# First group's norm chain two to three steps apart in the last head, first loads behind the sixth group's stores, latent stage without loops

## What was changed

Three things are changed. (1) The latent stage's loops over pairs of groups are written out on all engines, and the steps that looked one or two groups ahead are left out where there is no such group; with the loops, the last two groups ran moments, normalise and rstd for a ninth and tenth group, which wrapped round to the first two, and a turn of a ninth. (2) SyncE issues the first loads of queries, keys and values behind the stores of the sixth group, not of the fourth, and a wait that goes with them is dropped. (3) In the last head the steps of the first group's chain are spread: project, cut and attention moments at step 28 (29, 33 and 29 before), rstd and normalise at 31 (29), the residual and the second moments at 33 (30 and 32), the second rstd and normalise at 35 (32), the turn and its copies at 37 (36), the second group's turn at 39 (38). On VectorE the cut's instructions are issued ahead of the other parts of their step.

```diff
@@ -370,24 +370,21 @@
                 load_x(sp, 1)
                 for n, s in (("s1", s1), ("s2", s2), ("sh1", sh1), ("sh2", sh2), ("s3", s3)):
                     sp.dma_start(W[n][:, :], s).then_inc(ffn_loaded, 16)
-                for e in range(BATCH):
-                    with sp.Fori(e * QG // 2, (e + 1) * QG // 2) as i:
-                        for u in range(2):
-                            tok = ds(sp.snap((2 * i + u) * GT), GT)
-                            tiles = ds(sp.snap((2 * i + u) * TPG), TPG)
-                            sp.wait_ge(lo_ready, 3 * (2 * i + u + 2))
-                            for c in range(KV):
-                                sp.dma_start(q_dram[0, c * P:(c + 1) * P, tok], qh[u][:, c, :].bitcast(F32))\
-                                  .then_inc(stored[u], 16)
-                            sp.dma_start(k_dram[0, :, tok], kh[u][:, :].bitcast(F32)).then_inc(stored[u], 16)
-                            sp.dma_start(k_dram[1, :, tok], kl[u][:, :].bitcast(F32)).then_inc(stored[u], 16)
-                            sp.wait_ge(v_ready, 2 * i + u + 1)
-                            sp.dma_start(v_dram[:, :, tiles, :], vp[u][:, :, :, :]).then_inc(stored[u], 16)
-                    if e == 0:
+                for j in range(GROUPS):
+                    u = j % 2
+                    tok = slice(j * GT, (j + 1) * GT)
+                    sp.wait_ge(lo_ready, 3 * (j + 2))
+                    for c in range(KV):
+                        sp.dma_start(q_dram[0, c * P:(c + 1) * P, tok], qh[u][:, c, :].bitcast(F32))\
+                          .then_inc(stored[u], 16)
+                    sp.dma_start(k_dram[0, :, tok], kh[u][:, :].bitcast(F32)).then_inc(stored[u], 16)
+                    sp.dma_start(k_dram[1, :, tok], kl[u][:, :].bitcast(F32)).then_inc(stored[u], 16)
+                    sp.wait_ge(v_ready, j + 1)
+                    sp.dma_start(v_dram[:, :, j * TPG:(j + 1) * TPG, :], vp[u][:, :, :, :]).then_inc(stored[u], 16)
+                    if j == QG + 1:
 
                         for u in range(2):
                             sp.wait_ge(stored[u], STORES * 16 * (QG // 2 + 1))
-                        sp.wait_ge(lo_ready, 3 * (QG + 1))
                         load_qk(sp, A, q_dram, k_dram, 0, 0)
                         load_v(sp, A, v_dram, 0, 0)
                 sp.wait_ge(ffn_loaded, 16 * 5)
@@ -426,10 +423,11 @@
 
                 rstd_of(0, 0)
                 rstd_of(1, 1)
-                with pool.Fori(0, GROUPS // 2) as i:
+                for i in range(GROUPS // 2):
                     for u in range(2):
                         j = 2 * i + u
-                        rstd_of(j + 2, u)
+                        if j + 2 < GROUPS:
+                            rstd_of(j + 2, u)
 
                         pool.wait_ge(vf_ready, 1 + j + 1)
                         v = vf[u][:, :, :, :]
@@ -452,13 +450,14 @@
                     act.activation(xnT[u][:, :], psT[u][:, :], ACT.Copy).then_inc(xnT_ready, 1)
 
                 xnT_out(0, 0)
-                with act.Fori(0, GROUPS // 2) as i:
+                for i in range(GROUPS // 2):
                     for u in range(2):
                         j = 2 * i + u
                         act.wait_ge(stored[u], STORES * 16 * (i + 1))
                         act.wait_ge(proj_ready, 4 * j + 1)
                         act.activation(kh[u][:, :], psK[0:KV * LAT, :], ACT.Copy).then_inc(hi_ready, 1)
-                        xnT_out(j + 1, 1 - u)
+                        if j + 1 < GROUPS:
+                            xnT_out(j + 1, 1 - u)
                         for c in range(KV):
                             act.wait_ge(proj_ready, 4 * j + 2 + c)
                             act.activation(qh[u][:, c, :], psQ[c][:, :], ACT.Copy).then_inc(hi_ready, 1)
@@ -518,10 +517,11 @@
                 for j in range(2):
                     normalise(j, j)
                 dve.wait_ge(x_loaded[1], 16)
-                with dve.Fori(0, GROUPS // 2) as i:
+                for i in range(GROUPS // 2):
                     for u in range(2):
                         j = 2 * i + u
-                        moments(j + 2, u)
+                        if j + 2 < GROUPS:
+                            moments(j + 2, u)
                         dve.wait_ge(hi_ready, 3 * j + 1)
                         dve.tensor_tensor(kl[u][:, :], psK[0:KV * LAT, :], kh[u][:, :].bitcast(F32), ALU.subtract)\
                            .then_inc(lo_ready, 1)
@@ -529,7 +529,7 @@
                             dve.wait_ge(hi_ready, 3 * j + 2 + c)
                             dve.tensor_tensor(A["ql"][c][:, ds(j * GT, GT)], psQ[c][:, :], qh[u][:, c, :].bitcast(F32),
                                               ALU.subtract).then_inc(lo_ready, 1)
-                            if c == 0:
+                            if c == 0 and j + 2 < GROUPS:
                                 dve.wait_ge(t_ready, j + 1)
                                 normalise(j + 2, u)
 
@@ -556,7 +556,7 @@
                     last.then_inc(t_ready, 1)
 
                 turn(0, 0)
-                with pe.Fori(0, GROUPS // 2) as i:
+                for i in range(GROUPS // 2):
                     for u in range(2):
                         j = 2 * i + u
                         pe.wait_ge(xnT_ready, j + 1)
@@ -564,7 +564,8 @@
                         pe.wait_ge(lo_ready, 3 * j + 1)
                         pe.matmul(psK[0:KV * LAT, :], wkd_sb[:, :], xnT[u][:, :], start=True, stop=True)\
                           .then_inc(proj_ready, 1)
-                        turn(j + 1, 1 - u)
+                        if j + 1 < GROUPS:
+                            turn(j + 1, 1 - u)
                         for c in range(KV):
                             pe.wait_ge(lo_ready, 3 * j + 2 + c)
                             pe.matmul(psQ[c][:, :], q_w[:, c, :], xnT[u][:, :], start=True, stop=True)\
@@ -590,8 +591,9 @@
 
 
 NEXT = {name: STEP for STEP, names in {
-    27: ("y_turn", "y_out"), 29: ("project", "attention_moments", "attention_rstd", "attention_normalise"),
-    30: ("add_attention",), 32: ("x1_moments", "x1_rstd", "x1_normalise"), 33: ("cut",), 36: ("n_turn", "n_out", "n_low"), 38: ("y_turn_1", "y_out_1"),
+    27: ("y_turn", "y_out"), 28: ("project", "cut", "attention_moments"), 31: ("attention_rstd", "attention_normalise"),
+    33: ("add_attention", "x1_moments"), 35: ("x1_rstd", "x1_normalise"), 37: ("n_turn", "n_out", "n_low"),
+    39: ("y_turn_1", "y_out_1"),
 }.items() for name in names}
 
 
@@ -935,6 +937,15 @@
                         if p == TAIL:
                             job = ended(p - 1)
                             weigh_sum(job, h)
+                        if last and p == NEXT["cut"]:
+
+                            dve.wait_ge(cut_noted, HEADS)
+                            dve.tensor_scalar(W["w_cut"][:, :], W["w_cut"][:, :], 0.0, None, ALU.not_equal)\
+                               .then_inc(cut_noted, 1)
+                            dve.wait_ge(cut_noted, HEADS + 1)
+                            dve.reduce_max(F.cut[:, :], W["w_cut"][:, :], AX.X).then_inc(F.cut_found, 1)
+                            dve.wait_ge(F.cut_counted, 1)
+                            dve.tensor_copy(F.cut_count[0:1, 0:1], s_max[2][0:1, 0:1]).then_inc(F.cut_known, 1)
                         if last and p == NEXT["attention_moments"]:
                             F.attention_moments(dve, 0, s_max[0])
                         if last and p == NEXT["attention_normalise"]:
@@ -945,15 +956,6 @@
                             F.x1_normalise(dve, 0)
                         if last and p == NEXT["n_low"]:
                             F.n_low(dve, 0, s_max[1])
-                        if last and p == NEXT["cut"]:
-
-                            dve.wait_ge(cut_noted, HEADS)
-                            dve.tensor_scalar(W["w_cut"][:, :], W["w_cut"][:, :], 0.0, None, ALU.not_equal)\
-                               .then_inc(cut_noted, 1)
-                            dve.wait_ge(cut_noted, HEADS + 1)
-                            dve.reduce_max(F.cut[:, :], W["w_cut"][:, :], AX.X).then_inc(F.cut_found, 1)
-                            dve.wait_ge(F.cut_counted, 1)
-                            dve.tensor_copy(F.cut_count[0:1, 0:1], s_max[2][0:1, 0:1]).then_inc(F.cut_known, 1)
                         if p == STEPS // 2:
 
                             dve.wait_ge(w_lo_ready, h + 1)
```

## The computation

```python
def _layernorm(x, axis=-1, eps=1e-05):
    m = jnp.mean(x, axis=axis, keepdims=True)
    v = jnp.var(x, axis=axis, keepdims=True)
    return (x - m) / jnp.sqrt(v + eps)
...
    def _L0_attn_ref(x, wq, wk_down, wv_down, wk_up, wv_up, wo):
...
        scale = HEAD_DIM ** (-0.5)
        q = (x @ wq).reshape(Bq, Tq, N_KV, N_REP, HEAD_DIM)
        k_lat = (x @ wk_down).reshape(Bq, Tq, N_KV, D_LAT)
        v_lat = (x @ wv_down).reshape(Bq, Tq, N_KV, D_LAT)
        k = jnp.einsum('bkhl,ld->bkhd', k_lat, wk_up)
        v = jnp.einsum('bkhl,ld->bkhd', v_lat, wv_up)
        scores = jnp.einsum('bqhrd,bkhd->bhrqk', q, k) * scale
        causal = jnp.tril(jnp.ones((Tq, Tq), dtype=bool))
        scores = jnp.where(causal, scores, jnp.finfo(scores.dtype).min)
        probs = jax.nn.softmax(scores, axis=-1)
        y = jnp.einsum('bhrqk,bkhd->bqhrd', probs, v)
        y = y.reshape(Bq, Tq, N_HEADS * HEAD_DIM)
        return y @ wo
...
            return jnp.einsum('bsi,oi->bso', x, w) * s
        h = jax.nn.silu(_tlin(x, w1_w, w1_s)) * _tlin(x, w2_w, w2_s)
        h = jax.nn.gelu(_tlin(h, h1_w, h1_s), approximate=False)
        h = jax.nn.gelu(_tlin(h, h2_w, h2_s), approximate=False)
        return _tlin(h, w3_w, w3_s)
    x = L0_attn_x
    x = x + _layernorm(_L0_attn_ref(_layernorm(x, axis=-1), ...), axis=-1)
    x = x + _layernorm(_L0_ffn_ref(_layernorm(x, axis=-1), ...), axis=-1)
    return x
```

## Baseline

| | |
|---|---|
| time, median of 3 runs | 893.94 us (893.29 to 894.26) |
| profiled execution, its own time | 891.19 us |
| profiled execution, span | 889.1 us |
| granted TensorE clock, mean of the span | 0.971 |
| TensorE matmul busy | 835.7 us (94%) |
| VectorE busy | 642.3 us (72%) |
| ScalarE busy | 553.9 us (62%) |
| GpSimd busy | 654.1 us (74%) |

### One profiled run, no edit

One profiled execution on the slowest core, in us unless ns is written; L12 is line 12 of the kernel. 1 busy time (PEld: TensorE's weight loads), 2 busy tenths in 40 slices (PEclk: granted clock), 3 DMA queues, 4 the chain that ended last, 5 costly groups with the idle time before them and its releaser, 6 DMA issues. The chain is left out here.

```text
span 889.1 us, 13763 instructions
## 1 busy us (share of the span) xinstructions
PE 835.7 (94%) x4474; PEld 601.2 (68%) x4474; DVE 642.3 (72%) x1728; ACT 553.9 (62%) x1005; POOL 654.1 (74%) x504
## 2 busy tenths in 40 slices
PE   5857999999999999999999999999978999999995
PEld 4434767677677677676767767767656788787764
DVE  7957677777777777777777777777754778777765
ACT  2531666666666666666665666666545777777874
POOL 3630989899898898999989989889962344443332
PEclk9975999999999999999999999999998999999998
DMA  5578230420303303133042130331001010100000
GB/s 149 178 223 279 78 90 1 107 66 24 91 22 85 90 18 90 32 75 90 1 106 58 33 91 17 90 80 59 1 1 48 24 36 12 36 25 13 13 13 25
DMA packets 25204, 57.11 MB, mean 64 GB/s; under 512 B 4656, under 2 KB 13872, under 8 KB 21808
## 3 DMA queue, kind: packets, MB, share of 16 engines
q1 hardware_dynamic: 25136, 56.25, 23.4%
HBM read 37.32 MB, written 14.20 MB: 58 GB/s over the span
## 5 line engine op out<-in xcount | busy, mean ns | idle before, releaser
L743 POOL TENSOR_TENSOR rest<-prob 128x896 f16<-128x896 f32 (+2 forms) x315 | 504.8, 1633 | 60.7 <-ACT prob L844 60.7
L844 ACT ACTIVATE prob<-s_t 128x512 f32<-128x512 f32 (+1 forms) x576 | 303.3, 575 | 184.3 <-PE s_t L1001 99.8
L891 DVE TENSOR_REDUCE mpart<-s_max 128x1 f32<-128x512 f32 x384 | 261.2, 690 | 105.9 <-PE s_max L987 102.3
L987 PE MATMUL s_max<-ks,qs 96*128 96x512 f32 (+3 forms) x640 | 281.9, 449 | 5.0 <-DVEq L879 4.9
L1042 PE MATMUL acc<-prob,vs 128*99 128x512 bf16 (+3 forms) x640 | 225.1, 357 | 5.3 <-DVE rest L743 3.1
L1044 PE MATMUL acc<-rest,vs 128*99 128x512 f16 (+3 forms) x640 | 215.1, 347 | 0.0
L1001 PE MATMUL s_t<-qs,ks 128*128 128x512 f32 (+3 forms) x640 | 202.0, 389 | 0.0
L887 DVE CUSTOM_DVE_ANT_0 s_max<-s_max,mask_q 128x128 f32<-128x128 f32 (+3 forms) x256 | 125.9, 497 | 32.2 <-PE s_max L987 30.9
L987 PEld LDWEIGHTS s_max<-ks,qs 96*128 96x128 f32 x640 | 124.6, 196 | 29.3 <-issue 5.0
L1001 PEld LDWEIGHTS s_t<-qs,ks 128*128 128x128 f32 x640 | 121.6, 195 | 10.0 <-ACT prob L844 0.4
L1042 PEld LDWEIGHTS acc<-prob,vs 128*99 128x99 bf16 x640 | 80.3, 126 | 46.5 <-issue 12.1
(11 more groups left out here) (147 smaller groups left out, 960.5 us busy)
## 6 DMA issues: line engine op xcount, KB each, us to landing
ks<-k_parts SPq DMA_DIRECT2D x48, 256.0 KB, 6.3
qs<-q_parts SPq DMA_DIRECT2D x46, 256.0 KB, 4.1
vs<-v_parts SPq DMA_DIRECT2D x16, 396.0 KB, 5.0
q_parts<-qh SPq DMA_DIRECT2D x16, 256.0 KB, 2.2
q_parts<-ql SPq DMA_DIRECT2D x2, 2048.0 KB, 14.7
ql<-y_lat SPq DMA_DIRECT2D x8, 512.0 KB, 3.0
ffn_w_raw<-in_ffn_w SPq DMA_DIRECT2D x8, 352.0 KB, 3.0
out<-f_res SPq DMA_DIRECT2D x7, 256.0 KB, 2.3
```

The source lines that it names most:

```text
L743: eng.tensor_tensor(rest[n][:, 0:width], prob[n][:, 0:width], prob[n][:, :].bitcast(BF16)[:, 1::2][:, 0:width], ALU.subtract).then_inc(don ...
L844: act.activation(prob[k % NP_BUF][:, at:at + width], s_t[n % ST_BANKS][:, 0:width], ACT.Exp, scale=ESCALE).then_inc(exp_done, 1)
L891: dve.reduce_max(found, scores, AX.X).then_inc(max_done, 1)
L987: pe.matmul(bank[:, 0:width], qs[e][0:SROWS, q:q + P], ks[e][0:SROWS, c * GT:c * GT + width], start=True, stop=True).then_inc(smax_ready, 1)
```

## On the chip

The edit saved 1.7% of the run time.

The kernel takes 878.78 us (median of 4 runs, 877.82 to 881.50) against 894.1 us before; the ratio is 0.9832 with a 95% interval of 0.9806 to 0.9859, so 15.3 us less. The profiled execution took 877.89 us with a span of 876.1 us; that is 13.0 us less than the 889.1 us of before.

The account below looks back on a forecast made before the run. The prediction took the cycle of store buffers through SyncE to bound the latent stage, and TensorE's two waits to cost the last head 6.0 us. 893.9 - 8.5 - 2.5 = 882.9 us, forecast as 883.0 us, range 879.5 to 887.0.

Parts of the forecast that it names:

- the 2.5 us put on the last head: Last head: moving the cut to step 28 removes TensorE's second wait, similar stalls remain; 2.5 of 6.0 us gained.
- The fifth group's stores queue behind the first loads, and moving the loads saves 8.5 us.: Latent stage: the seventh group's 10.10 us wait falls to the usual 1.64 us, so attention starts 8.5 us earlier.
- The last two groups' stores, delayed by the issuing of the loads, hold up nothing but the end of SyncE's list; attention begins near 63 us and the loads have landed by then.: Latent stage's end: 4.0 us of load issuing delays only SyncE's list; loads issued from about 51 us land before attention, near 63.
- The strongest case for a slower time: Loads land some 8 us after the latent stage, and the norm chain blocks VectorE's rests 3 us more: 897 us; slower 0.03.
- The missing steps of the ninth and tenth groups, and TensorE not falling idle, give 3 to 5 us back.: Latent stage: leaving out these steps and keeping TensorE busy returns an estimated 3 to 5 us against the delayed last stores.
- The sum: Whole kernel: 893.9 - 8.5 - 2.5 = 882.9 us, from the latent stage and the last head.

## Review

### Why the prediction was right in its places and wrong in its size

The forecast was 883.0 us (879.5 to 887.0), faster with a chance of 0.94. The kernel got faster, at 878.78 us against 894.1 us, which is 0.7 us below the range. The main cause of the gain is the place of the first loads: with them alone behind the sixth group's stores, and nothing else changed, the kernel took 884.76 us against 892.51 us, half of the whole gain, and attention began 7.9 us sooner. The second cause is the last head, where the first group's norm chain was spread and the cut (the test of the feed-forward's weights, whose result TensorE waits for) moved to an earlier step: its part alone took 887.47 us against 892.51 us. The step of the forecast that failed is the 2.5 us put on the last head, which gave about twice as much.

- *The fifth group's stores queue behind the first loads, and moving the loads saves 8.5 us.* Right in its mechanism. ScalarE's copy of the seventh group waited 10.10 us for these stores before and 1.37 us after; with the loads moved and the loops kept it waited 1.71 us. Attention began 7.65 us sooner by the two traces; over all traces its start is at 71.41 to 72.74 us with this stage as before (three) and at 63.33 to 65.11 us with the loads moved (four), 8.5 us between the medians. The Trainium skill ("DMA: Bandwidth & Descriptors", "Queues, rings and completion order") says that each DMA engine consumes a ring's descriptors in order; the traces agree as far as they go: SyncE issued the fifth group's last store at 51.08 us behind the loads and it released ScalarE at 57.04 us, and with the loads moved the two times were 46.67 and 49.20 us.
- *The last two groups' stores, delayed by the issuing of the loads, hold up nothing but the end of SyncE's list; attention begins near 63 us and the loads have landed by then.* Right, at 63.76 us, but by little. The first scores start 1.0 us behind the issue of SyncE's last store, before (70.41 to 71.41 us), in the change (62.76 to 63.76 us) and with the loads alone moved (62.53 to 63.53 us); in all eight traces it is 0.99 to 1.03 us. So SyncE's list of loads and stores ends the stage now, and not the loads' landing: the key loads, issued by 56.0 us, landed within 7.0 us and so at least 0.7 us ahead of the first scores, and the value load landed near 63.8 us, long before its first reader at 83.2 us. The strongest case for a slower time, that attention would wait for the late loads, did not come.
- *The missing steps of the ninth and tenth groups, and TensorE not falling idle, give 3 to 5 us back.* Wrong as a reason for the start of attention, which did not need it: with the loads moved it began at 63.53 us with the loops and at 63.33 us without, since SyncE's list hides these steps. TensorE did fall idle, for 7.12 us ahead of attention. By time, though, the written-out loops are worth some 2 us: alone they took 890.13 us against 892.24 us (1.3 to 3.0 us less), with attention 1.0 us sooner, and on top of the moved loads 882.23 us against 884.76 us. The forecast had no term for that, and where they save the rest isn't shown.
- *The last head gives 2.5 us of the two stalls' 6.0 us.* This is the term that was mis-sized: it gave 4.7 us by the trace, and 5.0 us (2.9 to 6.7) when it was timed alone. The forecast took part of the idle time and left out what the stalls do to the work behind them. In before TensorE worked for 4.0 us at a granted clock of 0.57 and for 3.0 us at 0.53 behind the two stalls; with the shorter waits of the change, at most 1.86 us, the clock stayed at 1.00. Filling the stalls of before with useless products kept the clock at 1.00 and shortened the last head by 1.3 us, from 34.96 to 33.67 us; the stretch behind the first stall won nothing, because TensorE then waited for the cut, whose time VectorE and GpSimd set: in all five traces with the old order it came 21.61 to 21.65 us behind ScalarE's copy ahead of the chain, whatever the clock was. The change's last head, at the same full clock, took 30.24 us, 3.4 us less again. So the 2.5 us should have been some 3.4 us of waiting and 1.3 us of clock. With the cut alone put back to step 33, TensorE waited 5.18 us and then ran 3.1 us at 0.50, and the last head was 2.6 us longer than in the change; of these about 1.5 us, by estimate, are the half clock (3.1 us of work that takes half as long at full clock). The other 2.1 us came with the wider spacing of the norm chain. The Trainium skill ("TensorE: Matmul & The Clock Gate", "HAM oscillation — how this bites in real kernels") tells of a loop whose products start cold after each wait for a load. These traces agree for the waits of 2.91 to 5.18 us and show none of it behind waits of 1.86 us and less; and in one of them the clock fell only some 1.5 us after a stall of 3.09 us had ended.
- *The sum.* 8.5 + 2.5 = 11.0 us were forecast. The traces give 7.65 + 4.7 = 12.4 us in the two places and 0.6 us between them. The times differ by more, 15.3 us, and timed alone the latent stage's part gave 10.3 us (8.4 to 13.3) and the last head's 5.0 us. Of the 2.3 us between the medians' 15.3 us and the spans' 13.0 us the spread of single runs can hold all (890.73 to 894.42 us for before on one chip, and the profiled execution of before, at 891.19 us, was a short one); the 2 us that the written-out loops gave by time are of the same size. Which of the two it is stays open. The last head's 2.2 to 2.5 us alone would have left the time inside the range; together with these it came to lie 0.7 us below.

### What to carry to other kernels

A load that is early for its reader can be late for somebody else: on one queue it delays the stores behind it and whoever waits for their buffers, so place it behind the stores that gate a buffer, and then look at where the issuing engine's list ends. Where TensorE waits in order for a small result of another engine, size the wait by the idle time plus the work behind it that runs at the lower clock, but count that work only if no later wait swallows it. A small result that another engine waits for, such as the cut, belongs in a step where its inputs have long been there, ahead of the engine's longer work.

### What the runs showed of the hardware that was not expected

- In before the clock was near half for 3 to 4 us behind each of two stalls near 3 us, and behind the change's waits of 1.86 and 1.26 us it was 1.00. With the latent stage's part alone it fell some 1.5 us behind the first stall's end and stayed at 0.50 for some 10 us, across the second. Between two stalls on one chain, half the clock can cost nothing: the stretch of 4.0 us at 0.57 was hidden by the next wait.
- The feed-forward's groups take either 24.8 to 25.0 or 25.9 to 26.1 us (between the starts of successive groups' projections), and how many take the longer time differs from execution to execution: three of six intervals with only the loads moved, one in before and in the change, none with the cut put back. What decides it isn't shown; a long interval costs 1.1 us, where the eight runs of before on one chip lie within 3.7 us.
